# A vision transformer block on one core: W1 split once per expert, and the patches' bias as one more row on TensorE

## The chip, the cores and the metric

One Trainium2 chip, one of its cores. The metric is the device time of one execution in microseconds (us); runs are compared by their medians. Unless said otherwise, times are us from the start of the profiled execution's span. PE is TensorE, PEld its weight loads, DVE VectorE, ACT ScalarE, POOL GpSimd, and SP the engine that issues most DMAs.

## What is computed

64 images of 14 x 14 patches give 12,544 tokens of 192 values. Cut to what matters:

```python
h = patches @ W.T + b                                       # 768 pixels to 192 values
q, k, v = split(layernorm(h) @ W_attn.T)                    # q1, k1, q2, k2: 12 heads of 8; v: 12 of 16
# for (q1, k1) and (q2, k2), of shape (images, tokens, heads, 8):
s = einsum('bnqd,bnkd->bnqk', q, k) / sqrt(8)               # n is the token: 12 x 12 scores in each token
o = einsum('bnqk,bnkd->bnqd', softmax(s), v)
h = h + ((o1 - lam * o2) * (1 - lambda_init)) @ W_out.T
expert = argmax(softmax(layernorm(h) @ gate_w + gate_b - gate_center))
h = h + gelu(layernorm(h) @ w1[expert] + b1[expert]) @ w2[expert] + b2[expert]
```

So the attention is between the 12 heads of one token, and a tile of 128 tokens needs no other tile.

## The kernel before

Three stages follow each other, each a block in which every engine has its own program; a block ends when all engines have ended it.

`prepare` loads the constant weights, folds the gate into the patch and output weights (192 columns become 196), and issues the loads of the first two groups of patches.

`attend` works through 98 tiles of 128 tokens in steps, written out in full. In step t each engine takes one part of each of several tiles, the older tiles in later parts: the constants `PATCH_AT` to `SCATTER_AT` (lines 228 to 240) say how many steps a part lags. In a step PE does, in this order: the patch product of tile t into `p_h` (line 399, 6 products over the 768 pixels), the transposes of tile t-3 (407), the output product of t-9 (414, which waits for DVE's `h1_done` of the tile before, since `p_o` is one buffer), q, v and k of t-3 (436, 441), and the sums of the weighted values of t-8 (453, 18 transposes that add up). DVE does: the product of q and k of t-4 (529, which waits for ACT's copy of q and v), `h1` of t-10 (536), `h0 = p_h + bias` of t (543, which frees `p_h` for the next patch product), the softmax's parts (547 to 583) and the sum of the product over a head's 8 values (571). In even steps it makes the probabilities of a pair of tiles, in odd steps their maxima. ACT takes the mean and the squares of h0 (490, 502) and h1 (485, 497), normalizes (473), and copies q, v and other results out of PSUM (479, 508, 513). POOL multiplies values by weights (706), and scatters each finished row to its expert's region of `rows` in DRAM (720). An fp32 product shows as two PE instructions in the trace, so 6 patch products are 12 there.

`experts` reads back tiles of 384 rows, all of one expert, 36 tiles with two sets of buffers; a table made at the end of `attend` says which expert and which rows. For tile j+1, while tile j is in the products, DVE normalizes (901 to 908, with POOL's power at 868 and 870), splits W1 into a part with the upper bits and a rest (915, 918, with ACT's copy at 949), and after PE's transposes (973) splits x the same way (922, 926, ACT 951). The up product of a tile (987) is then made of float32r products of the parts: high x high, low x high, high x low. W1 and x lie in two pieces of 96 rows, so each of the 6 blocks of 128 hidden values takes 2 x 3 = 6 products, 36 for a tile, of 384 columns each. PE's order in a tile is: 36 up products, the transposes of tile j+1, 18 down products (999, 36 instructions) in three slots of 128 tokens, each slot waiting for DVE's `y_out` two slots before (938). POOL adds b2 to h1 (875), which needs the sum buffer free, that is the scatters of the tile two before landed, copies the token numbers (878), and scatters the three slots of the result (887). SP loads for tile j+2: w2, b1 and b2 after the down products of tile j, then rows, then W1 (840, 766, 776).

The core of PE's up products and of DVE's split:

```python
jobs = [(k, wp, xp) for k in range(ND) for wp, xp in HIGH_LOW]      # 2 pieces x 3
mm = nc.tensor.matmul(p_h[...], w1_part[u][wp][:, k, m*128:(m+1)*128], xn_part[u][xp][:, k, :], ...)
...
nc.vector.tensor_scalar(w1_upper, w1[u], UPPER, None, ALU.bitwise_and)   # line 915, each tile
nc.vector.tensor_tensor(w1_part[u][1], w1[u], w1_upper, ALU.subtract)    # line 918, each tile
```

## Time and profile before

| what | value |
|---|---|
| median of 3 runs | 1353.68 us (1352.85 to 1357.36) |
| the profiled execution's own time | 1352.18 us |
| its span, first to last instruction | 1350.1 us |
| granted clock, mean over the span | 0.975 of 2.4 GHz |
| busy: PE, PEld | 1188.5 us (88%), 1088.8 us (81%) |
| busy: DVE, ACT, POOL | 1050.5 us (78%), 563.2 us (42%), 939.2 us (70%) |
| the attention stage | about 25 to 834 us |
| the experts' stage | about 841 us to the end |

Busy time is summed over the whole span, and two stages with different limits lie in it: DVE is at nine tenths and more in the slices of the attention stage and at six in those of the experts, PE at nine in both. So the table says which engines can be the limit, and the windows and timelines of each stage say which is. The profiled execution lies 0.1% under the median.

### The profile page before, as it was taken

To read this page: it belongs to the slowest core of one execution; us is meant where nothing else is said; L and a number is where in the kernel's file an instruction comes from. 1 tells how busy PE (TensorE), PEld (TensorE's weight loads), DVE (VectorE), ACT (ScalarE), POOL (GpSimd) and SP (SyncE) were. 2 spreads that over 40 slices of the span, in tenths; PEclk is the share of its full clock that TensorE was granted. 3 is DMA by queue.
4 is the path that set the end of the run, shared out by engine and by line. 5 is a ranking of instruction groups with operands and counts; after the bars stand their busy time and mean duration, and the time that the engine had idled before them with its cause. 6 is when DMAs were issued, how large, how long until landed. Compare 5 with 4: busy or idle time off the path is not lost. (4 is left out here: it accounts for less than half of the span.)

```text
span 1350.1 us, 23080 instructions
## 1 busy us (share of the span) xinstructions
PE 1188.5 (88%) x7356; PEld 1088.8 (81%) x7356; DVE 1050.5 (78%) x1508; ACT 563.2 (42%) x1516; POOL 939.2 (70%) x848
## 2 busy tenths in 40 slices
PE   4899899999999999999989860799999999999996
PEld 4678778788788887878878650799999999999995
DVE  0799999999999999999999941666666666665662
ACT  1344444444444444444444430434343434344432
POOL 0366888989989889889888894355555555555552
PEclk9999999999999999999999995799999999999998
DMA  7202202022022020220200005345454545454540
GB/s 253 82 2 83 81 17 97 17 92 97 13 98 91 17 97 19 92 95 13 98 13 13 15 16 161 91 117 149 118 163 115 163 116 163 121 155 129 150 138 6
DMA packets 77578, 120.30 MB, mean 89 GB/s; under 512 B 14078, under 2 KB 50794, under 8 KB 77504
## 3 DMA queue, kind: packets, MB, share of 16 engines
q1 hardware_dynamic: 67616, 99.82, 24.3%
q0 software_dynamic: 9888, 19.54, 4.1%
q8 instruction: 41, 0.67, 0.2%
q14 instruction: 33, 0.27, 0.1%
HBM read 97.68 MB, written 22.62 MB: 89 GB/s over the span
## 5 line engine op out<-in xcount | busy, mean ns | idle before, releaser
L706 POOL TENSOR_TENSOR at_av_prod<-at_weight,at_qv 128x1536 f32<-128x1536 f32 x196 | 438.5, 2259 | 70.4 <-PE at_p_yT L453 69.4
L529 DVE TENSOR_TENSOR at_qk_prod<-at_qv,at_p_k 128x2304 f32<-128x2304 f32 x98 | 249.9, 2550 | 9.5 <-ACT at_qv L508 3.9
L571 DVE TENSOR_REDUCE at_score<-at_qk_prod 128x288 f32<-128x2304 f32 x98 | 249.3, 2544 | 0.0
L987 PE MATMUL experts_p_he<-experts_xn_part,experts_w_part 96*128 96x384 f32 x1296 | 239.0, 341 | 3.1 <-DVE experts_xn_part L926 3.1
L999 PE MATMUL experts_p_oe<-w,experts_hT 128*128 128x192 f32 x1296 | 225.7, 329 | 13.0 <-DVE experts_y_out L938 13.0
L987 PEld LDWEIGHTS experts_p_he<-experts_xn_part,experts_w_part 96*128 96x128 f32 x1296 | 228.4, 190 | 3.5 <-issue 3.5
L999 PEld LDWEIGHTS experts_p_oe<-w,experts_hT 128*128 128x128 f32 x1296 | 208.9, 190 | 23.1 <-DVE experts_y_out L938 23.1
L399 PE MATMUL at_p_h<-WT,x_sb 128*128 128x196 f32 x1176 | 214.7, 333 | 2.1 <-DVE at_h_sb L543 1.4
L958 ACT ACTIVATE experts_hT<-experts_p_he,b 128x384 f32<-128x384 f32 x216 | 125.5, 581 | 216.4 <-PE experts_p_he L987 216.4
L453 PE MATMUL at_p_yT<-ident,at_av_prod 128*128 128x128 f32 x1764 | 211.0, 274 | 4.2 <-POOL at_av_prod L706 4.2
L887 POOL DMA_INDIRECT out<-experts_y_out,experts_token x108 | 109.9, 1017 | 141.6 <-DVE experts_y_out L938 120.2
L453 PEld LDWEIGHTS at_p_yT<-ident,at_av_prod 128*128 128x128 f32 x1764 | 201.1, 142 | 7.1 <-POOL at_av_prod L706 4.9
L399 PEld LDWEIGHTS at_p_h<-WT,x_sb 128*128 128x128 f32 x1176 | 195.3, 193 | 3.3 <-DVE at_h_sb L543 2.6
L436 PE MATMUL at_p_qv<-WqkvT,at_xT 96*128 96x384 f32 x392 | 146.0, 494 | 2.7 <-ACT at_xT L479 2.7
L414 PE MATMUL at_p_o<-WoT,at_yT 128*128 128x196 f32 x392 | 88.3, 348 | 61.6 <-DVE at_rows L536 59.4
L414 PEld LDWEIGHTS at_p_o<-WoT,at_yT 128*128 128x128 f32 x392 | 61.7, 189 | 83.0 <-issue 77.8
L720 POOL DMA_INDIRECT rows<-at_rows,at_slot x98 | 102.4, 1045 | 17.9 <-issue 10.7
L875 POOL TENSOR_TENSOR experts_h1b<-experts_x_in,b 128x576 f32<-128x576 f32 x36 | 64.5, 1792 | 66.8 <-DMA out<-experts_y_out,experts_token 64.8
L513 ACT COPY at_yT<-at_p_yT 128x256 f32<-128x256 f32 x98 | 36.5, 373 | 155.2 <-PE at_p_yT L453 155.2
L938 DVE TENSOR_TENSOR experts_y_out<-experts_p_oe,experts_h1b 128x192 f32<-128x192 f32 x108 | 34.9, 347 | 83.9 <-PE experts_p_oe L999 83.9
L918 DVE TENSOR_TENSOR experts_w_part<-w,experts_w_upper 96x1536 fp32r<-96x1536 f32 x36 | 98.1, 2726 | 1.2
L508 ACT COPY at_qv<-at_p_qv 128x384 f32<-128x384 f32 x98 | 47.0, 479 | 121.7 <-PE at_p_k L441 121.7
(122 smaller groups left out, 1514.8 us busy)
## 6 DMA issues: line engine op xcount, KB each, us to landing
w<-w SPq DMA_DIRECT2D x72, 576.0 KB, 4.5
x_sb<-xT SPq DMA_DIRECT2D x84, 448.0 KB, 6.0
experts_x_in<-rows SPq DMA_DIRECT2D x36, 295.5 KB, 3.1
b<-b SPq DMA_DIRECT2D x36, 96.0 KB, 3.8
rows<-at_pad SPq DMA_DIRECT2D x7, 295.5 KB, 3.5
out<-experts_y_out,experts_token POOLq DMA_INDIRECT x108, 4.0
rows<-at_rows,at_slot POOLq DMA_INDIRECT x98, 2.6
w_nat<-tok_W SPq DMA_DIRECT2D x1, 576.0 KB, 4.5
```

The lines of the kernel that those rows point to most:

```text
L399: mm = nc.tensor.matmul(p_h[:, 0:DG], x_sb[t.half][:, k, t.slot * 128:(t.slot + 1) * 128], c["WT"][:, k, :], start=k == 0, stop=k == KI - 1)
L414: mm = nc.tensor.matmul(p_o[:, 0:DG], yT[:, k, :], c["WoT"][:, k, :], start=k == 0, stop=k == 1)
L436: nc.tensor.matmul(p_qv[:, 0:2 * D].rearrange("p (x f) -> p x f", x=2), xT[:, k, :], c["WqkvT"][:, k, :].rearrange("p (x f) -> p x f", x=3 ...
L453: mm = nc.tensor.matmul(p_yT[:, k, 0:128], av_prod[t.two][:, at:at + 128], c["ident"][:], is_transpose=True, start=n == 0, stop=n == piece ...
L529: nc.vector.tensor_tensor(qk_prod[:].rearrange("p (h k f) -> p h k f", h=HEADS, k=HEADS), q.broadcast_to([128, HEADS, HEADS, DV]), k.broad ...
L571: nc.vector.reduce_sum(score[t.parity][:, t.two * HEADS:(t.two + 1) * HEADS] .rearrange("p h k s -> p (h k s)"), qk_prod[:].rearrange("p ( ...
L706: last = nc.gpsimd.tensor_tensor(piece.rearrange("p (k h d) -> p k h d", k=HEADS, h=h1 - h0), w[:, :, h0:h1].broadcast_to(shape), v.unsque ...
L720: nc.gpsimd.indirect_dma_start(dram["rows"][0:ALL_ROWS, :], bass.IndirectOffsetOnAxis(ap=slot[t.half][:, t.slot:t.slot + 1], axis=0), rows ...
L887: nc.gpsimd.indirect_dma_start(out, bass.IndirectOffsetOnAxis(ap=token[u][:, i:i + 1], axis=0), y_out[u][:, i, :], None, bounds_check=N - ...
L958: nc.scalar.activation(hT[:, m, :], p_h[(KH * u + m) % 4][:, 0:TILE], ACT.Gelu, bias=b1[u][:, m:m + 1]).then_inc(gelu_done, 1)
L987: mm = nc.tensor.matmul(p_h[(KH * u + m) % 4][:, 0:TILE], w1_part[u][wp][:, k, m * 128:(m + 1) * 128], xn_part[u][xp][:, k, :], start=n == ...
L999: mm = nc.tensor.matmul(p_o[(SLOTS * u + i) % 2][:, 0:D], hT[:, k, i * 128:(i + 1) * 128], w2[u][:, k, :], start=k == 0, stop=k == KH - 1)
```

## The change

The bias. `c["bias"]` becomes one row, and PE adds it as a seventh patch product: weights `one_row` (1 x 128, ones), data the bias (1 x 196). DVE's line 543 is gone; ACT copies `p_h` to `h0_sb` and takes the mean from `p_h` itself. PE's next patch product waits for `mean_done` in place of `h0_done`.

W1. In `prepare`, SP issues the raw loads of experts 0 and 1 between the two groups of patches, rows 0 to 127 of W1 as one piece and rows 128 to 191 twice, under each other, as the second. In `attend`, DVE splits each expert once, experts 0 and 1 at the start of step 4, 2 in step 6, 3 in step 7; SP stores the parts in a scratch tensor in DRAM and copies w2, b1 and b2 of each expert into one row-wise scratch tensor, DRAM to DRAM, before it goes on to the third group of patches. In `experts`, one load of 128 x 3072 values brings both parts, another of 128 x 1350 values w2, b1 and b2; the W1 load waits for the up products that read its buffer. DVE's 915 and 918 and ACT's 949 are gone. The rows are loaded in two DMAs, with values 128 to 191 a second time, so that the second piece of x holds its upper part in rows 0 to 63 and its rest in rows 64 to 127. One product of 128 rows then makes high x high and high x low of that piece, and a block takes 5 products in place of 6.

```diff
+UP_JOBS = ((0, 0, 0), (1, 0, 0), (0, 0, 1), (0, 1, 0), (1, 1, 0))
...
+                load_patches(sp, c, a, 0, 0)
+                for e in range(2):
+                    load_raw(sp, c, a, e, e)
+                load_patches(sp, c, a, 1, GTOK)
...
+    SPLIT_IN = {4: (0, 1), 6: (2,), 7: (3,)}
...
+                for e in range(E):
+                    sp.wait_ge(w_low, e + 1)
+                    sp.dma_start(dram["w1_part"][e, :, 0], w1_high[e % 2][:]).then_inc(w_stored, 16)
+                    sp.dma_start(dram["w1_part"][e, :, 1], c["w1"][e % 2][:]).then_inc(w_stored, 16)
+                    if e + 2 < E:
+                        sp.wait_ge(w_stored, 32 * (e + 1))
+                        load_raw(sp, c, a, e % 2, e + 2)
+                for e in range(E):
+                    row = dram["w2"][e]
...
                 for g in range(2, GROUPS):
...
-                        wait(pe, h0_done, t.tile)
+                        wait(pe, mean_done, t.tile)
...
+                        mm = nc.tensor.matmul(p_h[:, 0:DG], c["one_row"][:], c["bias"][:], start=False, stop=True)
...
-                        act.wait_ge(h0_done, t.tile + 1)
-                        nc.scalar.activation(unread[1][:], h0_sb[t.u][:, 0:D], ACT.Copy, scale=-1.0 / D,
+                        act.wait_ge(patch_done, t.tile + 1)
...
+                        nc.scalar.copy(h0_sb[t.u][:], p_h[:, 0:DG]).then_inc(h0_done, 1)
+                        nc.scalar.activation(unread[1][:], p_h[:, 0:D], ACT.Copy, scale=-1.0 / D,
...
+                    for e in SPLIT_IN.get(u, ()) if isinstance(i, int) and i == 0 else ():
+                        low, high = c["w1"][e % 2], w1_high[e % 2]
+                        dve.wait_ge(c["w1_loaded"][e % 2], 48 * (e // 2 + 1))
+                        nc.vector.tensor_scalar(high[:].bitcast(I32), low[:].bitcast(I32), UPPER, None,
+                                                ALU.bitwise_and).then_inc(w_high, 1)
+                        dve.wait_ge(w_high, e + 1)
+                        nc.vector.tensor_tensor(low[:], low[:], high[:], ALU.subtract).then_inc(w_low, 1)
...
-                        nc.vector.tensor_tensor(h0_sb[t.u][:], p_h[:, 0:DG], c["bias"][:], ALU.add).then_inc(h0_done, 1)
...
+                    sp.dma_start(x_in[u][:, :, 0:D], row[:, :, 0:D]).then_inc(x_loaded[u], 16)
+                    sp.dma_start(x_in[u][:, :, D:KB + ROW], row[:, :, 128:ROW]).then_inc(x_loaded[u], 16)
...
-                        wait(sp, w_low, by_tile, passed)
-                        load_w1(sp, c, a, u, expert)
+                        wait(sp, up_done, sp.snap(i * (2 * KH) + (1 + u) * KH), passed)
+                        load_part(sp, c, dram, u, expert)
                         wait(sp, down_done, by_slot, passed)
-                        load_w2(sp, c, a, u, expert)
+                        load_w2(sp, c, dram, u, expert)
...
-                        jobs = [(k, wp, xp) for k in range(ND) for wp, xp in HIGH_LOW]
-                        for n, (k, wp, xp) in enumerate(jobs):
+                        for n, (wp, k, xp) in enumerate(UP_JOBS):
```

Three places where the order of the instructions moves; line numbers are those of each version.

PE in a step of the attention stage, before and then with the change (`p_h` is the patch product, `p_xT` the transposes, `p_o` the output, `p_qv` and `p_k` the projections):

```order
L399 MATMUL at_p_h<-WT,x_sb 128x196 x6
L407 MATMUL at_p_xT<-ident,at_xn 96x128 x2
L414 MATMUL at_p_o<-WoT,at_yT 128x196 x2
L436 MATMUL at_p_qv<-WqkvT,at_xT 128x384 x2
L441 MATMUL at_p_k<-WqkvT,at_xT 128x192 x2
```

```order
L426 MATMUL at_p_h<-WT,x_sb 128x196 x6
L428 MATMUL at_p_h<-bias,one_row 128x196
L435 MATMUL at_p_xT<-ident,at_xn 96x128 x2
L442 MATMUL at_p_o<-WoT,at_yT 128x196 x2
L464 MATMUL at_p_qv<-WqkvT,at_xT 128x384 x2
L469 MATMUL at_p_k<-WqkvT,at_xT 128x192 x2
```

and ACT in the same step, before and then with the change, from the mean of h1 to the copy of q and v:

```order
L485 ACTIVATE at_unread,at_neg_mean_h<-at_rows 128x192
L490 ACTIVATE at_unread,at_neg_mean<-at_h_sb 128x192
L497 ACTIVATE at_unread,at_squares_h<-at_rows,at_neg_mean_h 128x192
L502 ACTIVATE at_unread,at_squares<-at_h_sb,at_neg_mean 128x192
L508 COPY at_qv<-at_p_qv 128x384
```

```order
L513 ACTIVATE at_unread,at_neg_mean_h<-at_rows 128x192
L520 COPY at_h_sb<-at_p_h 128x196
L521 ACTIVATE at_unread,at_neg_mean<-at_p_h 128x192
L528 ACTIVATE at_unread,at_squares_h<-at_rows,at_neg_mean_h 128x192
L534 ACTIVATE at_unread,at_squares<-at_h_sb,at_neg_mean 128x192
L540 COPY at_qv<-at_p_qv 128x384
```

PE has one fp32 product more between the patch products and the transposes, and ACT a copy between the mean of h1 and that of h0, ahead of its copy of q and v.

DVE between steps 5 and 6 of the attention stage, before and then with the change (`w_0` is the raw W1 of the expert):

```order
L577 TENSOR_REDUCE at_p_e<-at_score 128x48
L583 TENSOR_TENSOR at_score<-at_score,at_p_e 128x576
L529 TENSOR_TENSOR at_qk_prod<-at_qv,at_p_k 128x2304
L543 TENSOR_TENSOR at_h_sb<-at_p_h,bias 128x196
L547 TENSOR_REDUCE at_p_e<-at_score 128x48
```

```order
L610 TENSOR_REDUCE at_p_e<-at_score 128x48
L616 TENSOR_TENSOR at_score<-at_score,at_p_e 128x576
L555 TENSOR_SCALAR at_w_high<-w_0 128x1536
L558 TENSOR_TENSOR w_0<-w_0,at_w_high 128x1536
L568 TENSOR_TENSOR at_qk_prod<-at_qv,at_p_k 128x2304
L580 TENSOR_REDUCE at_p_e<-at_score 128x48
```

The add of the bias is gone from the step, and the two passes over W1 of expert 2 stand ahead of the product of q and k; those of expert 3 stand so in step 7.

DVE in a tile of the experts' stage, before and then with the change (`p_te` are the transposed x, `y_out` the result):

```order
L905 BN_AGGR experts_mv_e<-experts_stats_e 128x2 x3
L908 TENSOR_SCALAR experts_xn_e<-experts_x_in,experts_mv_e,experts_rstd_e 128x192 x3
L915 TENSOR_SCALAR experts_w_upper<-w_1 96x1536
L918 TENSOR_TENSOR experts_w_part_1<-w_1,experts_w_upper 96x1536
L922 TENSOR_SCALAR experts_x_upper<-experts_p_te 96x384 x2
L926 TENSOR_TENSOR experts_xn_part_1<-experts_p_te,experts_x_upper 96x384 x2
L938 TENSOR_TENSOR experts_y_out<-experts_p_oe,experts_h1b_0 128x192 x3
```

```order
L944 BN_AGGR experts_mv_e<-experts_stats_e 128x2 x3
L947 TENSOR_SCALAR experts_xn_e<-experts_x_in,experts_mv_e,experts_rstd_e 128x256 x3
L955 TENSOR_SCALAR experts_x_upper<-experts_p_te 128x384 x2
L958 TENSOR_TENSOR experts_xn_part_1<-experts_p_te,experts_x_upper 128x384
L961 TENSOR_TENSOR experts_xn_part_1<-experts_p_te,experts_x_upper 64x384
L973 TENSOR_TENSOR experts_y_out<-experts_p_oe,experts_h1b_0 128x192 x3
```

Between the normalized x and its split nothing is left on DVE; the normalized rows have 256 values in place of 192, and the split works on 128 partitions in place of 96.

## Rows read from the trace of the kernel before

**Rows 1.** Windows by stage: stretch, length, busy PE, PEld, DVE, ACT, POOL; clock, DMA, GB/s.

```profile
40.00:80.00 40.00, 32.85 (x155) 26.60 (x154) 38.48 (x30) 15.22 (x45) 16.98 (x15) 0.91 0.19 70
...
400.00:600.00 200.00, 184.30 (x1200) 162.72 (x1200) 194.38 (x223) 93.73 (x325) 177.05 (x155) 1.00 0.19 69
...
1100.00:1200.00 100.00, 97.58 (x587) 95.14 (x586) 64.32 (x133) 43.87 (x62) 57.79 (x54) 1.00 0.51 148
```

**Rows 2.** Timeline, attention: start, duration in us, engine, line, [idle before <-releaser].

```profile
507.64 0.35 DVE L543 TENSOR_TENSOR at_h_sb<-at_p_h,bias 128x196 f32<-128x196 f32 x1
...
507.87 0.90 PE L414 MATMUL at_p_o<-WoT,at_yT 128*128 128x196 f32 x4 [0.94 <-DVE at_rows L536]
...
507.91 2.54 DVE L571 TENSOR_REDUCE at_score<-at_qk_prod 128x288 f32<-128x2304 f32 x1
...
512.52 2.15 PE L399 MATMUL at_p_h<-WT,x_sb 128*128 128x196 f32 x12
...
514.51 0.38 PE L407 MATMUL at_p_xT<-ident,at_xn 128*96 128x128 f32 x2
...
514.92 0.90 PE L414 MATMUL at_p_o<-WoT,at_yT 128*128 128x196 f32 x4
```

**Rows 3.** Timeline of DVE, attention: two products of q and k, 14 tiles apart.

```profile
511.95 2.54 DVE L529 TENSOR_TENSOR at_qk_prod<-at_qv,at_p_k 128x2304 f32<-128x2304 f32 x1
...
619.59 2.54 DVE L529 TENSOR_TENSOR at_qk_prod<-at_qv,at_p_k 128x2304 f32<-128x2304 f32 x1
```

**Rows 4.** Groups by line, 200 to 800 us: a product with 96 rows.

```profile
L441 PE MATMUL at_p_k<-WqkvT,at_xT 96*128 96x192 f32 x304 | 62.5, 329 | 0.0
```

**Rows 5.** Timeline, start of the attention stage.

```profile
29.67 2.26 PE L399 MATMUL at_p_h<-WT,x_sb 128*128 128x196 f32 x12 [0.53 <-DVE at_h_sb L543]
...
32.38 2.26 PE L399 MATMUL at_p_h<-WT,x_sb 128*128 128x196 f32 x12 [0.46 <-DVE at_h_sb L543]
...
32.63 0.19 ACT L490 ACTIVATION_READ_ACCUMULATOR at_unread<-at_h_sb 128x1 f32 x1
...
40.78 2.55 DVE L529 TENSOR_TENSOR at_qk_prod<-at_qv,at_p_k 128x2304 f32<-128x2304 f32 x1 [3.03 <-ACT at_qv L508]
```

**Rows 6.** Timeline, experts: the split of W1, first tile and later.

```profile
848.40 0.95 DVE L915 TENSOR_SCALAR experts_w_upper<-w 96x1536 int32<-96x1536 int32 x1
...
849.38 1.75 DVE L918 TENSOR_TENSOR experts_w_part<-w,experts_w_upper 96x1536 fp32r<-96x1536 f32 x1
...
1104.36 2.78 DVE L918 TENSOR_TENSOR experts_w_part<-w,experts_w_upper 96x1536 fp32r<-96x1536 f32 x1
```

**Rows 7.** Timeline, end of attention: last weight load issued, first expert matmuls.

```profile
833.50 0.53 SPq L776 DMA_DIRECT2D b<-b  x1
...
853.18 9.00 PE L987 MATMUL experts_p_he<-experts_xn_part,experts_w_part 96*128 96x384 f32 x36 [3.14 <-DVE experts_xn_part L926]
```

**Rows 8.** Timeline, experts: one tile from its up products to the next's.

```profile
868.39 6.57 PE L987 MATMUL experts_p_he<-experts_xn_part,experts_w_part 96*128 96x384 f32 x36
...
872.14 0.96 DVE L908 TENSOR_SCALAR experts_xn_e<-experts_x_in,experts_mv_e,experts_rstd_e 128x192 f32<-128x192 f32 x3 [1.85 <-POOL experts_rstd_e L870]
...
874.80 0.82 PE L973 MATMUL experts_p_te<-ident,experts_xn_e 128*96 128x128 f32 x6
...
879.91 2.22 PE L999 MATMUL experts_p_oe<-w,experts_hT 128*128 128x192 f32 x12 [0.39 <-DVE experts_y_out L938]
...
881.83 3.45 PE L987 MATMUL experts_p_he<-experts_xn_part,experts_w_part 96*128 96x384 f32 x18
```

**Rows 9.** DMA of the first 60 us, in 40 slices of 1.5 us.

```profile
GB/s 0 172 284 228 293 248 183 19 99 392 421 421 416 406 409 404 404 396 391 114 3 0 0 0 11 0 0 0 0 0 0 0 0 0 0 103 399 406 397 418
```

**Rows 10.** Timeline, experts: a tile's last scatter, and the sum waiting for it.

```profile
1099.45 0.97 POOL L887 DMA_INDIRECT out<-experts_y_out,experts_token  x1 [0.30 <-issue]
...
1103.81 1.72 POOL L875 TENSOR_TENSOR experts_h1b<-experts_x_in,b 128x576 f32<-128x576 f32 x1 [2.02 <-DMA out<-experts_y_out,experts_token]
```

**Rows 11.** Patch loads, line 221: time from issue to landing.

```profile
DMA to landing us min/median/max: 3.4/6.0/11.3
```

More of the change, by code:

```diff
@@ L71 @@
 UPPER = -4096
[L72 removed]
+KB = D - 128
+UP_JOBS = ((0, 0, 0), (1, 0, 0), (0, 0, 1), (0, 1, 0), (1, 1, 0))
+W2_ROW = KH * D + KH + D
 def wait(engine, sem, value, passed=None):
@@ L128, in _ @@
                 sp.dma_start(c["WT"][:, :, 0:D], a["tok_WT"].rearrange("(k p) h -> p k h", k=KI)).then_inc(loaded, 16)
-                sp.dma_start(c["bias"][:, 0:D], a["tok_b"].partition_broadcast(128)).then_inc(loaded, 16)
+                sp.dma_start(c["bias"][:, 0:D], a["tok_b"].unsqueeze(0)).then_inc(loaded, 16)
                 sp.dma_start(c["WqkvT"][:], a["W_attnT"].rearrange("(k p) f -> p k f", k=ND)).then_inc(loaded, 16)
@@ L137, in _ @@
                 sp.dma_start(gbias[:, 1, :], a["gate_center"].partition_broadcast(128)).then_inc(loaded, 16)
-                for half in range(2):
-                    load_patches(sp, c, a, half, half * GTOK)
+                load_patches(sp, c, a, 0, 0)
+                for e in range(2):
+                    load_raw(sp, c, a, e, e)
+                load_patches(sp, c, a, 1, GTOK)
             @block.gpsimd
@@ L157, in _ @@
                 pool.wait_ge(ids, 6)
+                nc.gpsimd.memset(c["one_row"][:], 1.0).then_inc(made, 1)
                 for e in range(E):
@@ L190, in _ @@
                 at += 2 * E
-                nc.vector.tensor_copy(c["bias"][:, D:DG], p_fold[:, at:at + E]).then_inc(made, 1)
+                nc.vector.tensor_copy(c["bias"][:, D:DG], p_fold[0:1, at:at + E]).then_inc(made, 1)
             @block.scalar
@@ L281, in attend @@
         number = sb("number_f", [128, GT])
+        w1_high = [sb(f"w1_high{i}", [128, 2, HID]) for i in range(2)]
         pad = sb("pad", [128, SLOTS, ROW])
@@ L396, in step @@
                             pe.wait_ge(x_loaded[t.half], t.i * (16 * KI) + 16 * KI)
[L397 removed]
+                        wait(pe, mean_done, t.tile)
                         for k in range(KI):
[L399 to L400 removed]
+                            nc.tensor.matmul(p_h[:, 0:DG], x_sb[t.half][:, k, t.slot * 128:(t.slot + 1) * 128],
+                                             c["WT"][:, k, :], start=k == 0, stop=False)
+                        mm = nc.tensor.matmul(p_h[:, 0:DG], c["one_row"][:], c["bias"][:], start=False, stop=True)
                         mm.then_inc(patch_done, 1)
@@ L500, in step @@
                     if t.there:
+                        act.wait_ge(h0_done, t.tile + 1)
                         act.wait_ge(mean_done, t.tile + 1)
@@ L537, in step @@
                                                 ALU.add).then_inc(h1_done, 1)
-                    t = At(i, u, PATCH_AT)
-                    if t.there:
-                        dve.wait_ge(patch_done, t.tile + 1)
-                        wait(dve, h1_done, t.tile - STEPS + 1)
-                        wait(dve, xn_done, t.tile - STEPS + 1)
-                        nc.vector.tensor_tensor(h0_sb[t.u][:], p_h[:, 0:DG], c["bias"][:], ALU.add).then_inc(h0_done, 1)
                     t = At(i, u, PROB_AT)
@@ L787, in ps @@
             return ctx.enter_context(nc.psum_tensor("experts_" + name, [p, 512], F32))
-        x_in = [sb(f"x_in{u}", [128, SLOTS, ROW]) for u in range(2)]
-        w1, w2, b1, b2, w_loaded = c["w1"], c["w2"], c["b1"], c["b2"], c["w_loaded"]
+        x_in = [sb(f"x_in{u}", [128, SLOTS, KB + ROW]) for u in range(2)]
+        w1_part, part_loaded, w2_loaded = c["w1_part"], c["part_loaded"], c["w2_loaded"]
+        w2 = [c["w2"][u][:, 0:KH * D].rearrange("p (k d) -> p k d", k=KH) for u in range(2)]
+        b1 = [c["w2"][u][:, KH * D:KH * D + KH] for u in range(2)]
+        b2 = [c["w2"][u][:, KH * D + KH:W2_ROW] for u in range(2)]
         h1b2 = [sb(f"h1b2_{u}", [128, SLOTS, D]) for u in range(2)]
@@ L797, in experts @@
         neg_half = sb("neg_half_e", [128, 1])
-        xn = [sb(f"xn_e{u}", [128, SLOTS, D]) for u in range(2)]
-        xn_part = [[sb(f"xn_part{part}_{u}", [KD, ND, TILE], F32R) for part in range(2)] for u in range(2)]
-        w1_part = [[sb(f"w1_part{part}_{u}", [KD, ND, HID], F32R) for part in range(2)] for u in range(2)]
-        x_upper = sb("x_upper", [KD, ND, TILE])
-        w1_upper = sb("w1_upper", [KD, ND, HID])
+        xn = [sb(f"xn_e{u}", [128, SLOTS, D + KB]) for u in range(2)]
+        xn_part = [[sb(f"xn_part{part}_{u}", [128, 2 - part, TILE], F32R) for part in range(2)] for u in range(2)]
+        x_upper = sb("x_upper", [128, 2, TILE])
         hT = sb("hT", [128, KH, TILE])
         y_out = [sb(f"y_out{u}", [128, SLOTS, D]) for u in range(2)]
-        p_t = [ps(f"p_te{k}", KD) for k in range(ND)]
+        p_t = [ps(f"p_te{k}") for k in range(2)]
         p_h = [ps(f"p_he{i}") for i in range(4)]
@@ L1022, in build @@
             "WT": sb("WT", [128, KI, DG]),
-            "bias": sb("bias", [128, DG]),
+            "bias": sb("bias", [1, DG]),
+            "one_row": sb("one_row", [1, 128]),
             "WqkvT": sb("WqkvT", [KD, ND, 3 * D]),
```

104 lines of the change are left out of this document (53 added, 51 removed).

## The prediction, made before the changed kernel ran

> **What bounds the kernel now.** I read the windows by stage first [rows 1]. Of the 200 us from 400 on, in the attention stage, DVE is busy 194.4 us, PE 184.3, POOL 177.1 and ACT 93.7: DVE is the limit, with PE close behind. Of the 100 us from 1100 on, in the experts' stage, PE is busy 97.6 us and DVE 64.3: PE alone is the limit. So work taken from DVE pays in the first stage and work taken from PE in the second, and the same work put on PE in the first has little room.
>
> How little, the timeline of one attention step shows [rows 2]. At 507.87 PE starts the output product after 0.94 us of waiting for DVE's `h1` (line 536); the next output product starts at 514.92, and in between PE waited for nothing. So a step is 14.92 - 7.87 = 7.05 us of PE's work. The pace is set by DVE: two products of q and k, 14 tiles apart, start at 511.95 and 619.59 [rows 3], 107.64 / 14 = 7.69 us a tile.
>
> For the experts I take one tile [rows 8]. The up products start at 868.39, the transposes at 874.80, the third slot of the down products at 879.91 and the next tile's up products at 881.83: 13.44 us, of which 6.41 are 36 up products, 5.11 the transposes and two slots with a wait of 0.39 for DVE's `y_out`, and 1.92 the last slot.
>
> **The change part by part.** The sum is made against the profiled execution's own 1352.18 us, 0.1% under the median of 1353.68.
>
> *The bias on PE.* DVE's add occupies it from 507.64 to 507.91, when the next instruction starts [rows 2]: 0.27 us a step. One more fp32 product of 196 columns is two instructions; 12 of them take 514.51 - 512.52 = 1.99 us, so two take 0.33. Its weights have one row in place of 128, and whether that is cheaper no row shows: by its arithmetic it would cost next to nothing, by its columns 0.33. The nearest row is a product with 96 rows and 192 columns, 0.206 us an instruction [rows 4], not cheaper than one with 128 rows and 196. So I take 0.33 and keep 0. A rule of the Trainium skill agrees with that end (TensorE: Matmul & The Clock Gate, section Why this matters for your kernels): a product over 32 rows takes as long as one over 128. By it PE's step would be 7.38 us, with the lower end 7.05.
>
> So DVE's step falls from 7.69 to 7.42, and PE's rises from 7.05 to 7.38. Two engines with nearly the same work hand each other single buffers (`p_k`, `p_o`, `p_h`), even and odd steps of DVE differ, and every seventh tile has more. They will seldom both be full: between 7.42 and today's 7.69 I take the middle, 7.54. From the tenth step to the last patch are 89 tiles: 89 x 0.15 = **-13**. The bounds are -24 (7.42) and +5 (DVE's saving is hidden, and the 0.06 by which 0.33 exceeds 0.27 shows). ACT's copy comes to about the 0.27 of DVE's; ACT works 94 of 200 us and its copy of q and v, for which DVE waits, comes after the k product, so that is covered; without the cover it would be 0.27 a tile, another 24.
>
> *The first steps.* Before the first product of q and k nothing covers PE. There it waited 0.45 us after a patch product for DVE's add (from 29.67 + 2.26 to 32.38 [rows 5]). Now it waits for ACT's copy, as long, and for the mean behind it, which ended at 32.82, 0.44 after PE had gone on. Three such gaps and four one-row products: 3 x 0.44 + 4 x 0.33 = **+2.6**.
>
> *The splits.* An expert costs DVE 0.98 us for the mask (848.40 to 849.38) and 1.75 for the subtraction, or 2.78 beside POOL's work [rows 6]; I take 128 partitions to cost what 96 do. Experts 0 and 1 are split before the first product of q and k, which DVE waits for until 40.78 [rows 5] with nothing else to do; their 5.5 us are hidden if the raw weights are there. Experts 2 and 3 fall where DVE is busy 38.5 of 40 us [rows 1], the first before POOL's products begin (step 7) and the second beside them: 2.7 + 3.7 = **+6.4** (0 to 15). In the five steps up to there DVE is spared its add: 5 x 0.27 = **-1.4**.
>
> SP now waits for those splits before it loads the third group of patches. The stores, the copies of w2 (2.8 MB) and the group (2.75 MB) stand behind each other: some 7 MB, at the 400 GB/s of the loads at the start [rows 9] 18 us, and DRAM to DRAM perhaps twice that for its part. SP gets there about three steps and the splits after 40.78, near 72, so the group lands near 90 to 97; tile 14 is due ten steps after 40.78, near 115. So I put it at nothing; late patches are a rival below.
>
> *Between the stages.* SP issues four weight DMAs fewer, 0.53 us each [rows 7], and x's split no longer stands behind W1's (0.95 and 1.75 us [rows 6], partly beside the transposes). Against that, the first two tiles' weights are 4.5 MB in place of 2.5, and the rows come after them: 5 us at 400 GB/s. I take **-2**, between -5 and +5. The first tile's up products, at a lower clock, take 9.00 us [rows 7]; a sixth less is **-1.5**.
>
> *The experts.* 30 up products in place of 36 take 6.41 x 30 / 36 = 5.34 us. The wait of 0.39 goes: `y_out` stood behind the split of W1, 3.7 us of DVE's time a tile. So 5.34 + (5.11 - 0.39) + 1.92 = 11.98 us. What is late next is the normalized x: it ended at 873.10, 4.7 us after the up products' start [rows 8]; with 256 values for 192 in each of three instructions (0.96 us together) a quarter to a third us more, so 5.0. PE asks for it at 5.34, which leaves 0.3. For jitter I add 0.1 to each tile: 13.44 - 12.08 = 1.36, times 34 tiles = **-46** (-36 with a stall of 0.4, -50 with none); the last tile has only the shorter up part, **-1**. W1's parts are loaded after the up products two tiles before, 2 x 11.98 - 5.34 = 18.6 us ahead of need; w2 a whole tile ahead.
>
> **Sum**: -13 + 2.6 + 6.4 - 1.4 - 2 - 1.5 - 46 - 1 = -55.9; 1352.2 - 55.9 = **1296 us**.
>
> **Rivals.**
> *PE has room in the attention stage.* Then DVE's whole saving counts, -24 for -13: 1285. A page of the Trainium skill would have it so (Perfetto Trace Analysis, section Identifying the Most-Contended Engine): TensorE's headroom is to be judged by the busy share of its weight loads, not of its products. Those are 162.7 of 200 us [rows 1], so by that rule a fifth of PE is free and 0.33 us a step would vanish in it. The trace speaks against it: in the 7.05 us of [rows 2] PE went from product to product without a wait, at a pace set by the columns. Chance 0.12.
>
> *Lockstep.* PE's longer step meets DVE's long even step at once, and nothing is gained in attention: +5 for -13, 1314. For it: DVE and PE wait for each other within each step. Against: PE still has its 0.6 us a step. Chance 0.12.
>
> *The normalized x is late.* The margin is 0.3 us, by my estimate of the wider instruction, and the chain runs over DVE, POOL's third scatter, POOL's power and DVE. With 12.6 us a tile the stage gives 29 in place of 46: 1313. Chance 0.12.
>
> *The DMA queue fills, and the end is slower.* A tile now moves 1.57 MB of W1, 0.69 of w2, 0.40 of rows and 0.30 of results: 2.96 MB. At the stage's 148 GB/s for a share of 0.51 [rows 1], 290 GB/s for the whole, that takes 10.2 of 11.98 us; at the 400 of [rows 9] 7.4. The place where it would bite is POOL's sum at line 875, which waits for the last scatter of the tile before to land: issued at 1099.45, the sum starts 4.36 us later [rows 10]. Behind it come the sum, 1.72, the token copy, no longer, and two more scatters at 1.27: a loop of 10.3 us at most. A landing of 6.0 us would fill the new tile, one over 7.6 us would make it slower than 13.44. Patch loads that queue behind each other landed after 6.0 us in the median and 11.3 at worst [rows 11]. With 8.5 a tile takes 14.5, 34 x 1.0 over today's in place of -46: 1376. Against: the scatters' landing falls at a tile's start, ahead of the big load, which waits for the up products. Chance 0.05.
>
> *Late patches, or splits that wait for their raw weights*: PE idles near tile 14, or DVE in steps 4 to 7. With 20 us: 1316. Chance 0.04.
>
> **How the numbers follow.** The forecast gets the remaining 0.55. Its own bounds, with the terms at their ends in part, are 1284 to 1310; the rivals at 1285, 1313, 1314 and 1316 belong into the range, which I set from 1280 to 1322 and so leave out the DMA rival and the tails. A measurement of this kernel tells 0.3%, 4 us, from no change. Faster 0.93: all cases but the DMA rival and a little for what I do not see; slower 0.05, same 0.02.
>
> **What would show it.** Right: experts' tiles of about 12.0 us with 30 up products and no wait of the third slot; attention near 7.5 us a tile, PE and DVE both over 95%; the first product of q and k some 3 us later, two gaps of 2.7 and 3.7 us before those of steps 6 and 7. Wrong: PE waiting for `xn` ahead of line 1007's transposes, POOL waiting longer for `out` than 4.4 us from its last scatter, PE waiting for patches near tile 14, or attention at 7.69 still.

## The result, and the profile after

The changed kernel takes 1294.9 us (median of 4 runs, 1293.1 to 1298.4) for 1354.4 before (4 runs beside them): a ratio of 0.956, 95% interval 0.953 to 0.959. The forecast was 1296, range 1280 to 1322. The profiled execution took 1295.7 us, its span is 1293.5, 56.6 less than before. The total is the forecast's; the parts are not:

| part, us | forecast | measured |
|---|---|---|
| attention, to the last product of q and k | -5.4 (-13 + 2.6 + 6.4 - 1.4) | +4.1 (781.08 to 785.19) |
| from there to the experts' first up products | -2 | +0.1 (72.10 to 72.20) |
| experts, first up products to the end | -48.5 (-1.5 - 46 - 1) | -60.8 (496.9 to 436.1) |

So attention gave 9.5 less than the sum had, the transition 2 less, and the experts 12 more. The windows by stage, columns as in [rows 1]:

```profile
40.00:80.00 40.00, 29.23 (x123) 21.80 (x122) 35.56 (x22) 13.25 (x42) 14.98 (x14) 0.87 0.54 174
400.00:600.00 200.00, 198.87 (x1260) 169.25 (x1260) 188.81 (x199) 98.83 (x361) 178.81 (x157) 1.00 0.16 58
1100.00:1200.00 100.00, 100.00 (x616) 99.69 (x615) 45.37 (x136) 36.27 (x66) 46.99 (x58) 1.00 0.77 253
```

In attention PE now has 198.9 of 200 us (184.3 before), and DVE fell from 194.4 to 188.8: the bound has moved from DVE to PE. In the experts' stage PE is full, and DVE has 45 us for 64. The pace of attention, two products of q and k 14 tiles apart, as in [rows 3]:

```profile
502.86 2.55 DVE L568 TENSOR_TENSOR at_qk_prod<-at_qv,at_p_k 128x2304 f32<-128x2304 f32 x1
...
609.61 2.54 DVE L568 TENSOR_TENSOR at_qk_prod<-at_qv,at_p_k 128x2304 f32<-128x2304 f32 x1
```

That is 106.75 / 14 = 7.625 us a step. Before it was 7.69, the forecast 7.54. Why PE is full, the timeline of its products and weight loads (PEld) in one step shows; it answers to [rows 2]:

```profile
496.03 2.15 PE L426 MATMUL at_p_h<-WT,x_sb 128*128 128x196 f32 x12
498.11 0.29 PEld L428 LDWEIGHTS at_p_h<-bias,one_row 1*128 1x128 f32 x2 [0.23 <-issue]
498.12 0.59 PE L428 MATMUL at_p_h<-bias,one_row 1*128 1x196 f32 x2
498.64 0.17 PEld L435 LDWEIGHTS at_p_xT<-ident,at_xn 128*96 128x96 f32 x2 [0.23 <-issue]
498.64 0.42 PE L435 MATMUL at_p_xT<-ident,at_xn 128*96 128x128 f32 x2
...
499.05 0.90 PE L442 MATMUL at_p_o<-WoT,at_yT 128*128 128x196 f32 x4
```

From the first patch product to the transposes are 2.61 us, where before there were 1.99 [rows 2], in this step and in every other from 400 to 600 us: the row costs 0.62, not 0.33. Its pair of instructions starts 2.09 us after the patch products began, 0.10 later than the transposes did before, and holds the transposes up by 0.52 more. The weight loads of the row and of the transposes behind it start with their products, after 0.23 us in which nothing is loaded.

The start of the stage, answering to [rows 5]:

```profile
22.89 4.26 PE L426 MATMUL at_p_h<-WT,x_sb 128*128 128x196 f32 x12 [0.67 <-PEq L124]
...
28.82 3.69 PE L426 MATMUL at_p_h<-WT,x_sb 128*128 128x196 f32 x12 [0.73 <-ACT at_unread L521]
...
43.64 2.56 DVE L568 TENSOR_TENSOR at_qk_prod<-at_qv,at_p_k 128x2304 f32<-128x2304 f32 x1 [14.90 <-ACT at_qv L540]
...
55.81 0.95 DVE L555 TENSOR_SCALAR at_w_high<-w 128x1536 int32<-128x1536 int32 x1
56.80 1.76 DVE L558 TENSOR_TENSOR w<-w,at_w_high 128x1536 f32<-128x1536 f32 x1
...
65.65 2.20 DVE L555 TENSOR_SCALAR at_w_high<-w 128x1536 int32<-128x1536 int32 x1
67.88 3.00 DVE L558 TENSOR_TENSOR w<-w,at_w_high 128x1536 f32<-128x1536 f32 x1
70.81 2.54 DVE L568 TENSOR_TENSOR at_qk_prod<-at_qv,at_p_k 128x2304 f32<-128x2304 f32 x1
```

The first product of q and k comes 2.9 us later than before (forecast 2.6), PE waits 0.73 for the mean in each gap, and the two splits stand in the steps named: expert 2's costs 2.67 as forecast, expert 3's 5.16 in place of 3.7.

A tile of the experts, answering to [rows 8]:

```profile
1098.96 0.82 PE L1007 MATMUL experts_p_te<-ident,experts_xn_e 128*128 128x128 f32 x6
...
1099.61 6.02 PE L1031 MATMUL experts_p_oe<-w,experts_hT 128*128 128x192 f32 x36
...
1105.33 5.52 PE L1018 MATMUL experts_p_he<-experts_xn_part,w_part 128*128 128x384 f32 x30
...
1106.90 0.97 POOL L926 DMA_INDIRECT out<-experts_y_out,experts_token  x1 [0.98 <-DVE experts_y_out L973]
...
1109.26 1.06 DVE L947 TENSOR_SCALAR experts_xn_e<-experts_x_in,experts_mv_e,experts_rstd_e 128x256 f32<-128x256 f32 x3 [1.99 <-POOL experts_rstd_e L909]
...
1110.19 1.28 POOL L914 TENSOR_TENSOR experts_h1b<-experts_x_in,w 128x576 f32<-128x576 f32 x1 [0.97 <-DMA out<-experts_y_out,experts_token]
1110.69 0.81 PE L1007 MATMUL experts_p_te<-ident,experts_xn_e 128*128 128x128 f32 x6
...
1111.42 0.19 POOL L917 CAST experts_token<-experts_x_in 128x3 int32<-128x3 f32 x1
```

From transposes to transposes are 11.73 us, below even the 11.98 without any jitter; over 25 tiles the mean is 11.73, before 13.43. The up products take 5.36 us as forecast, the normalized x is ready 4.99 us after their start as forecast (5.0), and PE waits for nothing at all. POOL's sum waits 0.97 us for the scatters, half of what it did, and starts 3.3 us after the last of them was issued, for 4.4 before [rows 10], so the DMA rival is out.

### The profile page after: what moved, and what is told of

It reads as the page before. It is cut to its first block and busy times, and to the rows that moved or that the text cites. A ratio compares the mean times of both kernels' runs of the same rounds, so it can differ in the third digit from the quotient of the medians.

```text
span 1293.5 us, 22968 instructions
## 1 busy us (share of the span) xinstructions
PE 1194.3 (92%) x7336; PEld 1075.4 (83%) x7336; DVE 921.2 (71%) x1346; ACT 529.3 (41%) x1614; POOL 872.8 (67%) x849
## 5 line engine op out<-in xcount | busy, mean ns | idle before, releaser
L992 ACT ACTIVATE experts_hT<-experts_p_he,w 128x384 f32<-128x384 f32 x216 | 125.7, 582 | 230.8 <-PE experts_p_he L1018 225.0
L1031 PE MATMUL experts_p_oe<-w,experts_hT 128*128 128x192 f32 x1296 | 216.6, 326 | 0.0
L1018 PE MATMUL experts_p_he<-experts_xn_part,w_part 128*128 128x384 f32 x1080 | 200.3, 343 | 1.8 <-DVE experts_xn_part L961 1.8
L1018 PEld LDWEIGHTS experts_p_he<-experts_xn_part,w_part 128*128 128x128 f32 x1080 | 189.7, 190 | 2.2 <-issue 2.2
L973 DVE TENSOR_TENSOR experts_y_out<-experts_p_oe,experts_h1b 128x192 f32<-128x192 f32 x108 | 38.6, 357 | 128.3 <-PE experts_p_oe L1031 128.3
L507 ACT COPY at_xT<-at_p_xT 96x256 f32<-96x256 f32 x98 | 36.0, 368 | 167.4 <-PE at_p_xT L435 167.4
L469 PEld LDWEIGHTS at_p_k<-WqkvT,at_xT 96*128 96x128 f32 x392 | 69.5, 191 | 34.9 <-DVE at_qk_prod L568 9.3
L464 PEld LDWEIGHTS at_p_qv<-WqkvT,at_xT 96*128 96x128 f32 x392 | 68.1, 190 | 36.3 <-ACT at_xT L507 4.3
L442 PE MATMUL at_p_o<-WoT,at_yT 128*128 128x196 f32 x392 | 84.4, 338 | 10.3 <-DVE at_rows L575 8.4
L947 DVE TENSOR_SCALAR experts_xn_e<-experts_x_in,experts_mv_e,experts_rstd_e 128x256 f32<-128x256 f32 x108 | 40.1, 427 | 68.1 <-POOL experts_rstd_e L909 68.1
```

Of the source, the lines that this page charges most:

```text
L442: mm = nc.tensor.matmul(p_o[:, 0:DG], yT[:, k, :], c["WoT"][:, k, :], start=k == 0, stop=k == 1)
L464: nc.tensor.matmul(p_qv[:, 0:2 * D].rearrange("p (x f) -> p x f", x=2), xT[:, k, :], c["WqkvT"][:, k, :].rearrange("p (x f) -> p x f", x=3 ...
L992: nc.scalar.activation(hT[:, m, :], p_h[(KH * u + m) % 4][:, 0:TILE], ACT.Gelu, bias=b1[u][:, m:m + 1]).then_inc(gelu_done, 1)
L1018: mm = nc.tensor.matmul(p_h[(KH * u + m) % 4][:, 0:TILE], w1_part[u][:, wp, k, m * 128:(m + 1) * 128], xn_part[u][xp][:, k, :], start=n == ...
L1031: mm = nc.tensor.matmul(p_o[(SLOTS * u + i) % 2][:, 0:D], hT[:, k, i * 128:(i + 1) * 128], w2[u][:, k, :], start=k == 0, stop=k == KH - 1)
```

## The experiments

Each is measured against the kernel before on the same chip. The pace of attention is read between two products of q and k 14 tiles apart, the expert tile between the starts of PE's transposes over 23 or more tiles.

### One part at a time

`e1_w1_alone` undoes the attention part, with the bias loaded to all 128 partitions again:

```diff
-                        wait(pe, mean_done, t.tile)
+                        wait(pe, h0_done, t.tile)
...
-                        mm = nc.tensor.matmul(p_h[:, 0:DG], c["one_row"][:], c["bias"][:], start=False, stop=True)
...
-                        nc.scalar.copy(h0_sb[t.u][:], p_h[:, 0:DG]).then_inc(h0_done, 1)
...
+                        nc.vector.tensor_tensor(h0_sb[t.u][:], p_h[:, 0:DG], c["bias"][:], ALU.add).then_inc(h0_done, 1)
```

> The changed kernel with its attention part undone: DVE adds a bias of 128 rows to the patches again, PE has no one-row product and waits for that add, ACT takes the mean from the sum. W1's part stays. Theory (from the trace after: a step of attention went from 7.69 to 7.625 us only, and the tiles of the experts to 11.73): the attention part is worth 0.064 x 89 = 6 us in the steady steps and costs some 3 us at the start, so this kernel stands at 1294.9 + 3 = 1298, between 1295 and 1301, attention at 7.69 us a step, experts at 11.73. One thing more can cost here: DVE now reaches the splits of experts 0 and 1 only behind its adds of the first four tiles, so their 5.5 us may partly lie ahead of the first product of q and k (up to +4). Rival 1, the terms as predicted (-13 and +2.6 for the bias, -46 for the experts): 1294.9 + 10.4 = 1305. Rival 2, the part costs more than it gives: under 1293.

`e2_bias_alone` puts the same lines, the other way round, into the kernel before.

> The kernel before with the attention part of the change alone: the bias as a one-row product on PE, ACT's copy, W1 as before. Theory: the steady steps give 0.064 x 89 = 6 us, the first gaps take 2.6 to 3, so 1354 - 3 = 1351, between 1348 and 1354, and a step of 7.6 us. Rival 1, the terms as predicted (7.54 a step): 1354 - 10.4 = 1343.5. Rival 2, the whole of DVE's saving (7.42 a step): 1354 - 21 = 1333.

Measured: e1 1299.5 us (5 runs), ratio 0.961 (0.960 to 0.963), a step of 7.69 us; e2 1348.6 us (12 runs), ratio 0.997 (0.996 to 0.999), a step of 7.625. Both agree with the theory, not with the terms as predicted. How far the product of q and k of a tile starts behind that of the kernel before, in us, shows what each part does along the stage:

| tile | changed kernel | e1, W1 alone | e2, bias alone |
|---|---|---|---|
| 0 | +2.9 | +1.7 | +3.0 |
| 3 | +10.2 | +9.3 | +2.6 |
| 16 | +9.4 | +9.3 | +1.7 |
| 48 | +6.4 | +9.0 | -1.4 |
| 96 | +4.1 | +8.0 | -3.6 |

The splits cost their 7.6 us once, with 1.7 before them in e1; the bias costs 3 at the start and earns it back at 0.07 a step. The whole attention part is worth 4 us in 1354.

### The experts: products or the wait?

`e3_six_products` adds a product to the five:

```diff
-UP_JOBS = ((0, 0, 0), (1, 0, 0), (0, 0, 1), (0, 1, 0), (1, 1, 0))
+UP_JOBS = ((0, 0, 0), (1, 0, 0), (0, 0, 1), (1, 0, 1), (0, 1, 0), (1, 1, 0))
```

> The changed kernel with a sixth product in each of the six groups of up products (W1's low part by x's low part, 128 rows), so 36 as before, on two pieces of 128 rows; nothing else differs. Theory: PE runs through a tile without a stop, so a tile costs its products: 6 x 0.178 = 1.07 us more, 12.80 us, and 36 x 1.07 = 38 in all: 1333. That would leave 13.44 - 12.80 = 0.64 us a tile for the stop of PE in the kernel before. Rival 1: a tile after the change is set by something besides PE (x's chain, POOL's scatters), and part of the six products is hidden: under 1325. Rival 2: what the tile gained beyond the forecast came from cheaper products, and 36 of them cost less than 1.0 us a tile more.

`e4_dve_split_back` puts two instructions of the size of the old split of W1 ahead of x's split on DVE; nobody reads their results:

```diff
                 def split(j, u):
+                    wait(dve, w_less, j)
+                    nc.vector.tensor_scalar(c["w1"][1][0:KD].bitcast(I32), c["w1"][0][0:KD].bitcast(I32), UPPER, None,
+                                            ALU.bitwise_and).then_inc(w_masked, 1)
+                    dve.wait_ge(w_masked, j + 1)
+                    nc.vector.tensor_tensor(c["w1"][0][0:KD], c["w1"][0][0:KD], c["w1"][1][0:KD],
+                                            ALU.subtract).then_inc(w_less, 1)
                     wait(dve, x_high, 2 * j)
```

> The changed kernel with work put back on DVE: in each tile of the experts, ahead of x's split, a mask and a subtraction over 96 x 1536 values, of two buffers that nobody reads then. PE has its 30 products as before this edit. Theory: what set the tile before was a chain on DVE, from the up products' start over the normalized x (+5.0 us), W1's split (3.7), x's split to y_out of the first slot, which PE's third slot waits for (it started 11.52 us after the up products, rows 8); its length does not depend on the number of products. So the third slot starts at about 11.5 again and the tile is 11.5 + 1.92 = 13.4 us: the whole gain of the experts is lost, 34 x 1.7 = 58: 1353, with a stop of PE ahead of the third slot of 1.4 to 1.8 us. Rival, the terms as the prediction added them (products and wait are independent): the stop returns with its 0.39 to 0.64 us alone, 1308 to 1317.

Measured: e3 1334.3 us (ratio 0.987, 0.985 to 0.989), a tile of 12.77, PE without a wait: the theory. e4 1340.7 us (0.991, 0.990 to 0.992), a tile of 13.00: nearer to the chain (13.4) than to independent terms (1308 to 1317 us), but 0.4 short of it. Its timeline, DVE, PE and POOL:

```profile
1103.27 5.50 PE L1024 MATMUL experts_p_he<-experts_xn_part,w_part 128*128 128x384 f32 x30
...
1107.25 1.06 DVE L947 TENSOR_SCALAR experts_xn_e<-experts_x_in,experts_mv_e,experts_rstd_e 128x256 f32<-128x256 f32 x3 [2.03 <-POOL experts_rstd_e L909]
1108.22 0.95 DVE L953 TENSOR_SCALAR w<-w 96x1536 int32<-96x1536 int32 x1
...
1109.20 2.71 DVE L956 TENSOR_TENSOR w<-w,w 96x1536 f32<-96x1536 f32 x1
1109.27 4.07 PE L1037 MATMUL experts_p_oe<-w,experts_hT 128*128 128x192 f32 x24
...
1110.25 1.71 POOL L917 CAST experts_token<-experts_x_in 128x3 int32<-128x3 f32 x1
...
1113.93 0.62 DVE L979 TENSOR_TENSOR experts_y_out<-experts_p_oe,experts_h1b 128x192 f32<-128x192 f32 x2
...
1114.35 2.22 PE L1037 MATMUL experts_p_oe<-w,experts_hT 128*128 128x192 f32 x12 [1.02 <-DVE experts_y_out L979]
...
1116.27 1.00 PE L1024 MATMUL experts_p_he<-experts_xn_part,w_part 128*128 128x384 f32 x4
```

The chain is there, counted from the start of the up products: x normalized at +5.0, W1's split to +8.6, x's split, `y_out` at +10.7, the third slot at +11.1 after a wait that has grown to 1.02 us, and 1.92 for that slot. In the kernel before the third slot came at +11.5 [rows 8]. The missing 0.4 is in a row that I had not read: there the mask of W1 also waited for W1's load, 0.6 us a tile. The waits of DVE in the kernel before, 900 to 1300 us (total, times, longest):

```profile
DVE experts_w_upper L915 <- DMA b<-b: 18.0, 30, 1.5
```

So the four tiles are 13.43 us (36 products, split on DVE), 13.00 (30, split on DVE), 12.77 (36, no split) and 11.73 (30, no split). Leaving out the sixth product while the split stays on DVE gives at most 0.43, and even that is the load's wait, which e4 does not have. Taking the split away alone gives 0.66; both together give 1.70.

The stretch from the first down product to the next tile's up products shows where the 0.66 lies. In the kernel before, the first two slots start here, and the up products follow at 881.83 [rows 8]:

```profile
875.46 4.07 PE L999 MATMUL experts_p_oe<-w,experts_hT 128*128 128x192 f32 x24
```

That is 6.37 us, with the third slot's wait in it. Without the wait the stretch takes 5.72 us (1099.61 to 1105.33 in the changed kernel), 0.65 less; in e4 it takes 7.00, 1.28 more than without, and 11.73 + 1.28 is e4's tile of 13.0. So PE's stops cost 0.65 and 1.28 us where their rows show 0.39 and 1.02 of waiting.

### The one-row product

`e5_no_row` drops the `one_row` product, and so leaves the patches' bias out of the result. `e6_full_rows` gives it 128 rows, with the bias loaded to all 128 partitions:

```diff
-                nc.gpsimd.memset(c["one_row"][:], 1.0).then_inc(made, 1)
+                nc.gpsimd.memset(c["one_row"][:], 1.0 / 128).then_inc(made, 1)
...
-            "bias": sb("bias", [1, DG]),
-            "one_row": sb("one_row", [1, 128]),
+            "bias": sb("bias", [128, DG]),
+            "one_row": sb("one_row", [128, 128]),
```

`e9_rows_32` and `e10_rows_64` do the same with 32 and 64.

> The changed kernel without the one-row product, so that the patches' bias is left out of the result; all else of the change stays. Theory: after the change PE sets the pace of attention (198.9 of 200 us busy, DVE 188.8), and the row costs it 0.52 us and delays the transposes by 0.1 more. Without them PE needs 7.05 us a step, DVE 7.42, and the pace falls from 7.625 to between 7.42 and 7.5: 89 x 0.12 to 0.2 = 11 to 18, with 2 at the start: 1275 to 1282, PE no longer at 99%. Rival: the pace of 7.62 comes from the order in which DVE and PE hand each other buffers, and PE only fills its time: 1291 to 1295, the same pace.

> The changed kernel with the bias product over 128 rows in place of one: weights of 1/128 everywhere, the bias on all partitions; the same columns. Theory: what makes the row dear is not its columns but the change of the weights' height from 128 rows to 1 and to 96: in the trace after, the weight loads of the row and of the transposes behind it each stand beside nothing (0.23 us of issue ahead of them, they start with their product), where in the trace before they run ahead under the products. With 128 rows the product costs its columns, 0.33, the stretch from the first patch product to the output product falls from 3.02 to 2.73 us, and the pace by 0.15 to 0.2: 1277 to 1284. Rival 1: the pair costs 0.5 us whatever its rows (another operand, a longer group): 1293 to 1296. Rival 2: 128 rows are dearer than one: over 1298.

> The changed kernel with the bias product over 32 rows (weights of 1/32, the bias on 32 partitions). Theory: the stop belongs to any change of the weights' height between 128 rows and fewer that is not 96, so 32 rows behave as one: the weight loads of the bias and of the transposes start with their products (0.23 us of issue ahead), 0.5 us for the pair, a pace of 7.62. Rival: only a single row is dear, or the cost falls with the rows: the pair near 0.33 to 0.4, a pace between 7.45 and 7.55.

> The same over 64 rows. Theory: as with 32 rows, or from here on as with 128 (96 rows follow 128 without a stop in the trace before, so the bound lies below 96): a pace of 7.62 or of 7.45. Rival, a cost in proportion to the missing rows: a pace halfway, 7.53.

Measured: e5 1274.8 us (ratio 0.942, 0.940 to 0.944) and e6 1280.2 (0.945, 0.943 to 0.947), both at 7.446 us a step; e9 1294.4 and e10 1294.8 (one run each), both at 7.625 after the first tiles. PE in e6, and the window of 200 us:

```profile
500.75 2.15 PE L426 MATMUL at_p_h<-WT,x_sb 128*128 128x196 f32 x12
502.58 0.36 PEld L428 LDWEIGHTS at_p_h<-bias,one_row 128*128 128x128 f32 x2
502.74 0.49 PE L428 MATMUL at_p_h<-bias,one_row 128*128 128x196 f32 x2
502.91 0.29 PEld L435 LDWEIGHTS at_p_xT<-ident,at_xn 128*96 128x96 f32 x2
503.08 0.38 PE L435 MATMUL at_p_xT<-ident,at_xn 128*96 128x128 f32 x2
...
503.38 0.90 PE L442 MATMUL at_p_o<-WoT,at_yT 128*128 128x196 f32 x4
```

```profile
400.00:600.00 200.00, 196.62 (x1292) 176.30 (x1291) 193.13 (x202) 99.92 (x362) 182.55 (x160) 1.00 0.20 70
```

and PE in e10:

```profile
504.18 0.29 PEld L428 LDWEIGHTS at_p_h<-bias,one_row 64*128 64x128 f32 x2 [0.23 <-issue]
504.18 0.60 PE L428 MATMUL at_p_h<-bias,one_row 64*128 64x196 f32 x2
504.70 0.17 PEld L435 LDWEIGHTS at_p_xT<-ident,at_xn 128*96 128x96 f32 x2 [0.23 <-issue]
```

With 128 rows each weight load runs 0.16 us ahead of its product, the pair costs 0.34 (502.74 to 503.08), and from the first patch product to the transposes are 2.33 us. The pace is the same as without any such product, so PE no longer sets it, and DVE, at 193 of 200 us in both runs, is the bound again. With 64 rows the picture is that of one row, 0.52 us and no load ahead, and so it is with 32 (503.91 to 504.43). So the columns were priced rightly and the height was not. The products behind, the transposes, have weights of 128 rows and 96 columns, so the height goes from 128 to few and back to 128, not to 96 as I wrote ahead of e6; weights of 96 rows do stand in the step, in the products for q, v and k. A rule of the Trainium skill would explain it (TensorEngine Tiling (Array Packing), sections Tiling Modes and Performance Considerations): products over at most 64 or 32 rows can use the array in another tiling mode, and a change of mode drains the engine. The trace agrees in its pattern: 1, 32 and 64 rows stop PE's weight loads twice a step, 96 and 128 do not. Which mode the array was in, no run shows.

### The splits

`e7_split_5_6` and `e8_split_early` move the splits of experts 2 and 3. In e8, POOL's first product also waits until the parts are stored, as some of them lie in its buffer:

```diff
-    SPLIT_IN = {4: (0, 1), 6: (2,), 7: (3,)}
+    SPLIT_IN = {4: (0, 1), 5: (2,), 6: (3,)}      # e7
+    SPLIT_IN = {4: (0, 1, 2, 3)}                  # e8, and in SP's program of attend, first of all:
+                for e in range(2):
+                    load_raw(sp, c, a, 2 + e, 2 + e)   # to qk_prod and av_prod[1]; parts to idle tiles
```

> The changed kernel with the splits of experts 2 and 3 in steps 5 and 6 in place of 6 and 7, ahead of POOL's first products. Theory: expert 3's split cost 5.2 us because it ran beside POOL's products (mask 2.20, subtraction 3.00, against 0.95 and 1.76 without); here it costs 2.7, and DVE does not wait for the raw weights, which land near 46 and 56: 2.5 us less, 1292.4. Rival 1: expert 2's raw weights are late for step 5, and the gain is eaten: 1295. Rival 2: the slower mask has another cause than POOL and moves along: 1295.

> The changed kernel with all four experts split ahead of the first product of q and k: the raw weights of experts 2 and 3 are loaded behind the second group of patches into tiles that attention uses later, their high and low parts go to others that are idle then. Theory: DVE waits there anyway (14.9 us in the trace after), so the 2.7 and 5.2 us in steps 6 and 7 vanish and nothing takes their place: 7 to 8 us less, 1287. Rival 1: the weights land too late, behind the patches (2.4 MB more, 6 us), and DVE splits expert 3 after 43.6: 1289 to 1292. Rival 2: the stores delay the first patches and PE: 1295.

Measured: e7 1294.4 us (0.957, 0.955 to 0.958), no different from the changed kernel; e8 1288.3 (0.951, 0.950 to 0.953). Expert 3's split in e7, and DVE in e8:

```profile
56.49 0.95 DVE L555 TENSOR_SCALAR at_w_high<-w 128x1536 int32<-128x1536 int32 x1
57.48 1.76 DVE L558 TENSOR_TENSOR w<-w,at_w_high 128x1536 f32<-128x1536 f32 x1
```

```profile
35.21 0.96 DVE L560 TENSOR_SCALAR at_w_high<-at_qk_prod 128x1536 int32<-128x1536 int32 x1 [6.20 <-DMA at_qk_prod<-w]
...
38.94 1.83 DVE L564 TENSOR_TENSOR at_av_prod<-at_av_prod 128x768 f32<-128x768 f32 x2
43.95 2.55 DVE L575 TENSOR_TENSOR at_qk_prod<-at_qv,at_p_k 128x2304 f32<-128x2304 f32 x1 [3.19 <-ACT at_qv L546]
```

Ahead of POOL's products expert 3's split costs 2.7, as expert 2's: it was POOL that made it 5.2. But of the gain little was left at the end. Against e9, whose start and splits are those of the changed kernel, e7 leads by 2.8 us at tile 3, by 1.7 from tile 12 on and by 0.7 at tile 96; where that went stays open, and 0.7 us can't be told in the total. In e8 the splits end at 40.8, the first product of q and k still waits for ACT, and the gain stands, 6.6 us.

### The parts that paid, together

`e11_full_early`: e8 with `one_row` and `bias` of 128 rows, the bias tile zero but for its first row.

> The changed kernel with the bias product over 128 rows (weights of ones, a bias tile that is zero but for its first row, loaded as one row as in the changed kernel) and all four experts split ahead of the first product of q and k. If the parts add: the 128 rows give 14.7 (1294.9 to 1280.2), the early splits 6.5, and the preparation ends 2.2 us sooner than with the bias broadcast to 128 partitions (first patch product at 23.0 for 25.2): 1271 to 1273, attention at 7.45 us a step. Rival: the early splits collide with the faster start (raw weights landing at 35 to 38, the first product of q and k near 41): 1274 to 1276.

Measured: 1270.3 us (5 runs, 1269.8 to 1271.5), ratio 0.938 (0.937 to 0.940): the parts add. It is 25 us under the changed kernel and 84 under the one before; the first product of q and k starts at 40.65, the step is 7.45 us, the tile of the experts 11.73.

## Why the prediction came out as it did

**The bound and its place** were read rightly: DVE with PE close behind in attention, PE alone for the experts. The views after show both, and that PE took over in attention.

**The bias** is the step that failed: "by its arithmetic it would cost next to nothing, by its columns 0.33". It costs 0.52 to 0.62, because with weights of 1, 32 or 64 rows PE's weight loads stop before and after them. I had bounded it by 0.33 from above; the row of 96 rows that I leant on [rows 4] is no neighbour of one row, as e9 and e10 show. The rule of the Trainium skill that I set beside it (TensorE: Matmul & The Clock Gate, section Why this matters for your kernels), that a product over 32 rows takes as long as one over 128, does not hold for such a product among others of full height: 0.52 us for 0.34. The term came out as -13 forecast, about -6 measured; at 0.34 it is 89 x (7.69 - 7.446) = -22, close to its own bound of -24. So the "middle" of 7.54, my guess for two nearly full engines that hand each other buffers, was wrong on its own too: in e6 DVE runs within 0.03 us of its 7.42 while PE is 98% busy. That also speaks against the lockstep rival.

**The rival that judges PE by its weight loads** is refuted in its reason: they were 169 of 200 us after the change, and yet PE set the pace, since taking the row away (e5) sped it up.

**Late patches**, the smallest rival, did not come: the third group had landed by 106 us, later than the 90 to 97 that I gave it (a copy of w2 from DRAM to DRAM took about 14 us to land), but PE waited for no patches between 80 and 200 us. In **the DMA rival** the landing above which a tile is slower comes out at 7.5 us, not 7.6 (13.44 less the 5.94 of the rest of its loop).

**The first steps**, +2.6, came out as +2.9, but by two errors: the preparation ended 2.0 us sooner (22.89 for 24.88; in e1 and e6, with the bias broadcast to 128 partitions again, the first patch product starts at 24.49 and 25.20; in e11, with 128 rows but one loaded, at 22.86; with the broadcast the last of the constant loads, which PE waits for, landed later: PE's first product of all starts at 14.94 before and at 12.95 with the change), and four patches then took 4.9 us longer. 1.4 of those are one patch product of 3.69 us that took 2.26 in e7, where nothing differs up to there; why stays open.

**The splits**, +6.4, cost 7.8: expert 2 as forecast, expert 3 5.2 for 3.7, because the mask too is slower beside POOL, and I had given the slow price only to the subtraction. Of the -1.4 for DVE's spared adds e2 shows 0.8, from +3.0 at tile 0 to +2.2 at tile 5.

**Between the stages** nothing was gained: the rows are waited for 1.4 us longer, and the shorter way from the transposes to the up products gives 1.3 back. A tile's rows now come in two DMAs, the second issued 0.87 us after the first (844.97 and 845.84); whether the larger weights ahead of them cost the rest is not shown.

**The experts**, -48.5, gave -60.8. The products were priced rightly (e3: 12.77 for 36, 11.73 for 30). Mis-sized was the stop, "the wait of 0.39 goes": it was worth 0.66 (e3), and 0.65 of it lies in the stretch of the down products. The row of that stretch shows the 36 products at 6.02 us, though the next ones start after 5.72, so neighbours overlap in it; the row's wait counts only from the end that it shows for the products ahead of it. And the 0.1 of jitter did not come. e4 shows that what mattered is that the split left DVE's chain: as long as it is there, fewer products only make PE wait longer.

**The total** came within 1 us of the forecast because the misses of +9.5, +2 and -12 us nearly cancel. That is luck, not accuracy. The sign and the range did not hang on it: with the misses of one side alone the total would have been about 1284 or 1308, both within the range.

## What to carry to other kernels

Price a small product that is put among others by its rows as well as its columns: look in the trace whether its weight load, and that of the product behind it, still run ahead; padding it to 128 rows gave 15 us here. A wait of PE was worth more than its idle time in the row (0.65 us for 0.39), and it belongs to a chain: shorten PE's work and the wait grows (e4: 1.02), unless the chain is shortened with it. Work that is done once belongs where its engine waits anyway and no neighbour slows it.
